# Combining the outputs of experts 16 to 29 as float32r parts instead of float32

### Which function is being tuned?

```python
router_logits = jax.nn.silu(hidden_states @ router_w1) @ router_w2
expert_probs = jax.nn.softmax(router_logits.transpose(0, 2, 1), axis=-1)
expert_weights, token_indices = jax.lax.top_k(expert_probs, cap)
expert_weights = expert_weights / (expert_weights.sum(-1, keepdims=True) + 1e-09)
expert_inputs = jax.vmap(lambda h, i: h[i])(hidden_states, token_indices)
gate = jax.nn.silu(jnp.einsum('becd,edf->becf', expert_inputs, w1))
value = jnp.einsum('becd,edf->becf', expert_inputs, w2)
expert_out = jnp.einsum('becf,efd->becd', gate * value, w3)
weighted = expert_out * expert_weights[..., None]

def combine(idx, vals):
    return jnp.zeros((s, d), vals.dtype).at[idx.reshape(-1)].add(vals.reshape(-1, d))
output = jax.vmap(combine)(token_indices, weighted)
```

### What does the change do?

For experts 16 to 29 (`SPLIT_END` is 30) the routing weight is moved out of GpSimd's matrix, which becomes zeros and ones in float32r. ScalarE takes the expert's output from PSUM with the weight times 0.5 as its scale and rounds it to float32r; VectorE computes what the rounding left, also float32r, and the two stand side by side as 256 columns of one matmul. So PSUM holds two sums for these experts, of the rounded parts and of the rests. VectorE adds both to x in four operations (`residual_most`). Experts 30 and 31 stay as they were, in float32; their sum is begun anew in the same banks, after those four operations. The two halves of the weighted outputs and the zero-one matrices take the buffers of the gather, `xn_hi`, `xn_lo` and `oh`, with a ring of four experts.

```diff
+        half_weight = sb("half_weight", [128, 2, E1])
+        SPLIT_END = 2 * E1 - 2
...
+        def weighted_of(e, part=slice(0, 2)):
+
+            ring = (xn_hi, xn_lo)[e % 2][:, 4 * (e // 2 % 2):4 * (e // 2 % 2) + 4, :]
+            return ring.rearrange("p (k w) d -> p k w d", k=2)[:, :, part, :]
+
+        def taken_of(e):
+
+            return oh[:, :, :, :].rearrange("p u e s -> p (u e s)")[:, 256 * (e % 4):256 * (e % 4) + 256]\
+                .rearrange("p (k t) -> p k t", k=2)
...
                 for k in range(2):
-                    ins = pool.tensor_scalar(ohw_of(e)[:, k, :], count[:, :], slot[:, h, 0, k, e % E1:e % E1 + 1],
-                                             slot[:, h, 1, k, e % E1:e % E1 + 1], ALU.is_equal, ALU.mult)
+                    at = slot[:, h, 0, k, e % E1:e % E1 + 1]
+                    if not E1 <= e < SPLIT_END:
+                        ins = pool.tensor_scalar(ohw_of(e)[:, k, :], count[:, :], at, slot[:, h, 1, k, e % E1:e % E1 + 1],
+                                                 ALU.is_equal, ALU.mult)
+                    else:
+                        ins = pool.tensor_scalar(taken_of(e)[:, k, :], count[:, :], at, None, ALU.is_equal)
...
-                if e >= E1 + 8:
-                    pool.wait_ge(Y.part, (e - 8 - E1) // 4 + 1)
+                if e == E1:
+                    pool.wait_ge(G.got, B)
+                if E1 + 4 <= e < SPLIT_END:
+                    pool.wait_ge(Y.part, (e - 4 - E1) // 4 + 1)
...
+                if h == 1:
+                    dve.tensor_scalar(half_weight[:, :, :].rearrange("p k e -> p (k e)"), bank[1 - h][:, 2 * E1:4 * E1], 0.5, None,
+                                      ALU.mult).then_inc(R.half, 1)
...
+            def residual_most(w):
+
+                dve.wait_ge(Y.part, 4)
+                after(dve, Y.most, 2 * w)
+                for k in range(2):
+                    part = x_all[:, HB + 4 * k:HB + 4 * k + 4, :]
+                    at = 256 * k + 128 * w
+                    dve.tensor_tensor(part, banks[:, 0:4, at:at + 128], part, ALU.add).then_inc(Y.most, 1)
+
+            def weighted_rest(e):
+
+                dve.wait_ge(X1.eo_hi, 2 * (e - E1) + 2)
+                for k in range(2):
+                    dve.scalar_tensor_tensor(weighted_of(e)[:, k, 1, :], bank[6 + e % 2][:, D * k:D * k + D],
+                                             half_weight[:, k, e - E1:e - E1 + 1],
+                                             weighted_of(e)[:, k, 0, :].bitcast(F32), ALU.mult, ALU.subtract).then_inc(X1.eo_lo, 1)
...
+                if E1 < e <= SPLIT_END:
+                    weighted_rest(e - 1)
+            residual_most(0)
+            residual_most(1)
+            dve.wait_ge(Y.most, 4)
             residual(1, 0)
             residual(1, 1)
...
+                if E1 <= e < SPLIT_END:
+                    act.wait_ge(R.half, 1)
+                    for k in range(2):
+                        act.activation(weighted_of(e)[:, k, 0, :], bank[6 + e % 2][:, D * k:D * k + D], ACT.Copy,
+                                       scale=half_weight[:, k, e - E1:e - E1 + 1]).then_inc(X1.eo_hi, 1)
+                    return
...
-                after(pe, X1.eo_sb, e - 1)
+                after(pe, X1.eo_sb, min(e - 1, E1))
+                after(pe, X1.eo_lo, 2 * (e - 1 - E1))
...
-                    mm = pe.matmul(bank[n][:, 128 * k:128 * k + 128], ohw_of(e)[rows, k, :], eo_of(e)[rows, k, :],
-                                   start=first, stop=last)
+                    if not E1 <= e < SPLIT_END:
+                        at = (128 if e < E1 else 256) * k
+                        mm = pe.matmul(bank[n][:, at:at + 128], ohw_of(e)[rows, k, :], eo_of(e)[rows, k, :],
+                                       start=first, stop=last)
+                    else:
+                        mm = pe.matmul(bank[n][:, 256 * k:256 * k + 256], taken_of(e)[rows, k, :],
+                                       weighted_of(e)[rows, k, :, :].rearrange("p w d -> p (w d)"), start=first, stop=last)
...
-                pe.wait_ge(X1.eo_sb, end)
+                if end <= SPLIT_END:
+                    pe.wait_ge(X1.eo_lo, 2 * (end - E1))
+                else:
+                    pe.wait_ge(X1.eo_sb, E1 + end - SPLIT_END)
+                    pe.wait_ge(Y.most, 4)
                 pe.wait_ge(X1.ohw, end)
                 after(pe, Y.x_new, 2)
                 for e in range(first, end):
                     for k in range(2):
-                        mm = combine(e, k, e == E1 and k == 0, e == 2 * E1 - 1 and k == 1)
+                        mm = combine(e, k, e in (E1, SPLIT_END) and k == 0, k == 1 and e in (SPLIT_END - 1, 2 * E1 - 1))
```

More of the change, by code:

```diff
@@ L262, in build_program @@
                             "exp rsum norm turned p_sb p_odd o o_sb proj x_new stats")
-        R = named(sem, "r", "wide count tok picks xn tr xT hid th h logit max ex step topx top turned slot")
+        R = named(sem, "r", "wide count tok picks xn tr xT hid th h logit max ex step topx top turned slot half")
         G = named(sem, "g", "hi lo told oh got xg")
-        X1 = named(sem, "x", "gv tanh a h eo eo_sb ohw")
-        Y = named(sem, "y", "part sum x_new stored")
+        X1 = named(sem, "x", "gv tanh a h eo eo_sb eo_hi eo_lo ohw")
+        Y = named(sem, "y", "part sum most x_new stored")
         def down_rows(n):
@@ L1041, in residual @@
                 part = x_all[:, HB * h + 4 * k:HB * h + 4 * k + 4, :]
-                dve.tensor_tensor(part, banks[:, 0:4, 128 * k:128 * k + 128], part, ALU.add).then_inc(Y.x_new, 1)
+                at = (128, 256)[h] * k
+                dve.tensor_tensor(part, banks[:, 0:4, at:at + 128], part, ALU.add).then_inc(Y.x_new, 1)
+            def residual_most(w):
[11 more added lines that the diff above has]
+                                             weighted_of(e)[:, k, 0, :].bitcast(F32), ALU.mult, ALU.subtract).then_inc(X1.eo_lo, 1)
             for e in range(2 * E1):
```

### What did one profiled run look like?

One profiled execution on the slowest core, in us unless ns is written; L12 is line 12 of the kernel. 1 busy time (PEld: TensorE's weight loads), 2 busy tenths in 40 slices (PEclk: granted clock), 3 DMA queues, 4 the chain that ended last, 5 costly groups with the idle time before them and its releaser, 6 DMA issues.

```text
span 504.3 us, 13570 instructions
## 1 busy us (share of the span) xinstructions
PE 477.5 (95%) x5109; PEld 376.4 (75%) x5113; DVE 357.4 (71%) x992; ACT 292.7 (58%) x1000; POOL 235.7 (47%) x331
## 2 busy tenths in 40 slices
PE   3999999999999999999999999799989999999996
PEld 2576666747678877888778777688757897899995
DVE  6788999787686668666686665857867779535553
ACT  3666656555676677666777657665674445513332
POOL 6664635145366554475544755233331990081430
PEclk9999999999999999999999999999999999999999
DMA  8900000000001110011000000022201200010001
GB/s 229 238 9 3 3 3 3 3 7 1 4 2 34 33 36 6 29 34 34 4 3 1 3 3 3 0 66 66 65 1 51 78 1 1 2 41 4 2 1 43
DMA packets 21872, 14.48 MB, mean 29 GB/s; under 512 B 5928, under 2 KB 21136, under 8 KB 21808
## 3 DMA queue, kind: packets, MB, share of 16 engines
q1 hardware_dynamic: 20704, 13.31, 9.9%
q10 hardware_dynamic: 1104, 0.30, 0.3%
HBM read 12.30 MB, written 1.05 MB: 26 GB/s over the span
## 4 chain that ended last, share of the span: by engine, by line
PE 69%; DVE 11%; issue 8%; POOL 5%; ACT 4%; DMA 1%; DVEq 0%; POOLq 0%
PE bank L1814 10%; PE bank L1758 6%; PE bank L1585 5%; PE bank L1823 5%; PE bank L1578 5%; PE bank L1565 5%; PE bank L1537 5%; PE bank L1490 5%; PE bank L1548 4%; PE bank L1557 4%; PE bank L1830 3%; POOL work L459 2%; ACT work L1184 2%; DVE work L792 2%; DVE negmax L782 2%
## 5 line engine op out<-in xcount | busy, mean ns | idle before, releaser
L497 POOL TENSOR_TENSOR work<-work,rsum 128x496 f32<-128x496 f32 x64 | 64.2, 1014 | 122.2 <-DVE rsum L798 122.2
L1184 ACT ACTIVATE work<-bank,negmax 128x124 f32<-128x124 f32 x256 | 90.4, 392 | 52.4 <-DVE ipa_s L784 52.3
L532 POOL TENSOR_SCALAR work<-work,slot 128x128 f32<-128x128 f32 x64 | 50.3, 801 | 44.6 <-DVE slot L873 25.7
L1184 ACT ACTIVATION_READ_ACCUMULATOR work<-bank,negmax 128x1 f32 x256 | 60.1, 235 | 0.0
L1814 PE MATMUL bank<-work 128*128 128x256 f32 x224 | 53.4, 381 | 0.0
L1333 ACT ACTIVATE work<-bank 128x256 f32<-128x256 f32 x64 | 24.6, 385 | 40.8 <-PE bank L1814 30.3
L1033 DVE SCALAR_TENSOR_TENSOR work<-work,bank 128x256 f32<-128x256 f32 x64 | 26.9, 420 | 28.7 <-ACT work L1333 28.3
L305 DVE TENSOR_TENSOR x_all<-bank,x_all 128x128 f32<-128x128 f32 x16 | 4.7, 292 | 56.8 <-PE bank L1758 54.8
L480 POOL TENSOR_TENSOR work<-work 128x512 f32<-128x512 f32 (+2 forms) x48 | 39.3, 818 | 11.8 <-DVE work L754 9.3
L629 DVE TENSOR_REDUCE work<-bank 128x8 bf16<-128x1024 f32 x32 | 39.0, 1220 | 7.6 <-PE bank L1375 7.2
L1814 PEld LDWEIGHTS bank<-work 128*128 128x128 f32 x224 | 40.3, 190 | 4.7 <-DVE work L1036 0.2
(11 more groups left out here) (199 smaller groups left out, 1104.0 us busy)
## 6 DMA issues: line engine op xcount, KB each, us to landing
work<-in_L_ffn_w_dram SPq DMA_DIRECT2D x42, 128.0 KB, 2.4
x_all<-in_x_dram SPq DMA_DIRECT2D x4, 256.0 KB, 5.9
out_dram<-x_all SPq DMA_DIRECT2D x4, 256.0 KB, 2.5
ctx_all<-in_ctx_dram SPq DMA_DIRECT2D x4, 192.0 KB, 6.0
ctx_all<-in_L_ffn_w_dram SPq DMA_DIRECT2D x6, 128.0 KB, 2.2
work<-in_L_xattn_Wq_dram SPq DMA_DIRECT2D x1, 512.0 KB, 6.5
work<-in_L_xattn_Wo_dram SPq DMA_DIRECT2D x1, 512.0 KB, 8.5
work<-in_L_ffn_We_dram SPq DMA_DIRECT2D x1, 512.0 KB, 6.6
```

The source lines that it names most:

```text
L497: pool.tensor_tensor(part, part, rsum1[:, b % 2, CH * n:CH * n + CH].unsqueeze(2).broadcast_to((128, CH, ORG)), ALU.mult).then_inc(Z.norm, 1)
L532: ins = pool.tensor_scalar(ohw_of(e)[:, k, :], count[:, :], slot[:, h, 0, k, e % E1:e % E1 + 1], slot[:, h, 1, k, e % E1:e % E1 + 1], ALU. ...
L1184: ins = act.activation(p1[:, b % 2, n, c, 0:ORG], blocks(bank[n])[:, c, 0:ORG], ACT.Exp, bias=negmax1[:, b % 2, h:h + 1], accum_out=sums1[ ...
```

### What were the times without the change?

| | us |
|---|---|
| median of 3 runs (lowest, highest) | 506.51 (506.22, 508.09) |
| the profiled execution | 506.04 |
| span of its profile | 504.3 |
| TensorE busy | 477.5 (95%) |
| VectorE busy | 357.4 (71%) |
| ScalarE busy | 292.7 (58%) |
| GpSimd busy | 235.7 (47%) |
| TensorE's granted clock | 1.00 |

### Faster or slower?

About level: a run takes 0.31% less time than it did.

The two kernels were run side by side, 20 times each. The kernel before took 507.59 us (506.22 to 508.52), the changed one 505.55 us (504.25 to 507.66). The ratio is 0.9969, with a 95% interval from 0.9957 to 0.998: the change saves 0.31%, or 1.6 us of the 506.51 that the prediction started from.

A forecast was written before the change was run, and what follows sets the result against it. The prediction took TensorE's back-to-back matmuls to bound the second half of the experts. From 506.51 us, 3.5 us gained less some 1.7 us for the end additions leaves 1.8 us: 504.8 us predicted, range 503.3 to 507.2.

The forecast's parts named there:

- What bounds the kernel there: Second half of the experts: TensorE's matmuls run back to back from 452 us on, with the combining matmuls on that chain.
- The gain of the parts: Combining of experts 16 to 29: each part falls from 2.00 to about 1.0 us, giving back 3.5 us in all.
- The feared case: Combining matmuls: loading float32r weights keeps a group at its old time, kernel about 507.8 us; no separate chance given.
- Why combining is cheaper: Combining matmuls: two float32 records become one float32r record of 256 columns, streaming in about 0.12 us, four row groups at once.
- The additions at the end: Before the last two experts' combining: waiting for VectorE's four additions of 0.65 to 0.69 us takes back some 1.7 us.
- The added work per expert: VectorE before each gating: two operations of about 0.29 us, 0.6 us, fit into 0.88 us of idle time.
- The feared other side: VectorE and ScalarE slack fails: each gating slips about 0.25 us, fourteen times; kernel about 508 us; no separate chance given.

### Why was the prediction right, and where one term was mis-sized?

The forecast was 504.8 us, a small gain within 0.5%. The ratio to the kernel before, 0.9969, puts the changed kernel at 504.9 us from the same start, 506.51; the median of its 20 runs was 505.55 us while the kernel before came out at 507.59 beside it. Its sum was 3.5 us gained less 1.7 us paid back, 1.8 us in all; measured were 2.97 less 1.39 and 0.02, 1.56 us. In what follows a part is the combining of four experts at once, and the half part that of experts 28 and 29. Point by point:

- **What bounds the kernel there.** The forecast said that TensorE's matmuls stand back to back in the second half of the experts, so that what combining saves is saved in the end. It held: in the changed kernel an expert's down products still take 0.89 us and its gate and up products 1.73 us, back to back, and the combining alone got shorter.
- **The gain of the parts: mis-sized.** The forecast halved a part, from 2.00 to 1.0 us, and the half part with it, for 3.5 us in all. Measured were 1.15 us and 0.68 us, a gain of 2.97 us. Only the cost per expert halved, from 0.45 to 0.235 us. A part also has a piece that does not depend on how many experts it combines, and the forecast halved it too: 2.00 - 4 x 0.45 = 0.20 us before and 1.15 - 4 x 0.235 = 0.21 us after. The kernel before showed it already, since combining two experts took 1.10 us and not 1.00, and combining the sixteen experts of the first half took 7.43 us, 0.23 more than 16 x 0.45. The feared case that loading float32r weights keeps a part at its old 2.00 us did not come. It was not VectorE's new work that kept the part at 1.15 us: with that work left out it took 1.15 us too. The trace shows the engine's weight loads idle for 0.33 us before the parts looked at, before and after the change, and the first down products after a part take 1.09 us instead of 0.89. They also take 1.09 us behind a group of matmuls of 32 weight columns, at 438.83 us of the kernel before. The Trainium skill, "TensorEngine Tiling (Array Packing)", Key Properties, says that changing the tiling mode drains the engine; by that rule each part pays at its start and its end, and the trace agrees, with about 0.2 us at either side. No run here changed the number of parts, so that cause is argued, not shown; that the piece is there, and is paid once in each part, is measured.
- **Why combining is cheaper: the right price, without its lower limit.** The forecast argued by columns: a float32r record of 512 columns in 0.23 us, so 256 in about 0.12, and four row groups at once. By that a record costs 29 ns and an expert's 8 records 0.23 us; 0.235 was measured. The argument holds only because 256 columns lie right at a limit that it did not name. With 128 float32r columns instead of 256 a part took 1.04 us, only 0.11 less, and a record 27.5 ns where its columns would need 14; with 256 columns read as float32 a part took 3.67 us and a record 54 ns. So the change won because the records went from 16 to 8 an expert while each still cost 28 to 29 ns; halving the columns once more won only 0.11 us a part. What the floor of about 28 ns is made of was not isolated. It is not the bare issue of records: in the first attention sixteen bf16 records on four row groups took 0.42 us where a single record lasts 0.22 by the mean, so (0.42 - 0.22) / 15 = 13 ns each. Their weight loads last 94 ns by the mean, those of the 32-bit types here 187 ns, twice as long, which speaks for the loads but does not show it. The Trainium skill, "TensorE: Matmul & The Clock Gate", LDWEIGHTS (loading the stationary operand), gives a load of 128 columns 128 / 1.2 = 107 ns whatever its number of rows, and an estimate by it, with four row groups at once, is 27 ns a record. The float32r run of 128 columns, at 27.5, agrees with that estimate; the bf16 records, at 13, do not, and the loads recorded here last 187 and 94 ns and not 107, so the measurements decide.
- **The additions at the end.** The forecast saw that the last two experts have to wait for four additions on VectorE, and put the price at 1.7 us. It was 1.39 us: with the additions and the wait for them left out, the stretch from the first half's combining to the last additions fell from 47.97 to 46.57 us and the gap vanished. The longer parts explain little of that miss, for they put off both sides of the wait: VectorE's last gating product by 3 x 0.15 = 0.45 us and TensorE's last down products by 0.45 + 0.08 = 0.53 us, which leaves 0.08 us. Another 0.1 us is that TensorE started 496.90 - 494.20 = 2.70 us behind that gating product, where the forecast had 2.8; the rest is rounding in the forecast's sum. That the end of the wait, forecast near 496.8, came at 496.90 is luck in part, as this trace entered the stretch 0.21 us earlier than that of the kernel before. The two misses, 0.53 us too much gained and 0.3 us too much paid back, partly cancel, and to that extent the good number is luck too.
- **The added work per expert.** The forecast put VectorE's two new operations at 0.6 us in a hole of 0.88 us. They took 0.61 us, 0.35 us each with some overlap, and with them left out the stretch was the same 47.97 us. The feared other side, a slip of each expert's gating, did not come, though VectorE's idle time right ahead of the gating products fell from 19.1 to 0.3 us from 452 us on.

The main cause of the measured outcome: 14 experts are combined with half the TensorE records at nearly the same price of a record (28 ns before, 29 after), which gives back 2.97 us on an engine that has no idle time there, and 1.39 us of that is lost again because TensorE stands still before the last two experts until VectorE has taken the first sum out of the banks. Without those additions and the wait for them 1.40 us come back.

### What carries over to other kernels?

Where small matmuls run on several row groups at once, price them by record and by column and take the larger: 32-bit records cost 27.5 to 29 ns each here up to 256 float32r columns, so the second 128 columns cost only 0.015 us per expert. Read a group's fixed piece from two sizes of it before scaling it; the two groups of two and of four experts, 1.10 and 2.00 us, would have given the 0.2 us. And where a sum is split off and its banks are used again, see whether taking out the first sum falls at the end: waiting for four additions of 0.67 us took back nearly half of what the split had won, 1.39 of 2.97 us.

### What did the runs show of the hardware that was not expected?

- A float32r matmul of only 128 columns on a 32-row group is hardly cheaper than one of 256: a part took 1.04 us with 128 columns and 1.15 us with 256.
- Reading the same bits as float32 instead of float32r took an expert's combining of 256 columns from 0.235 to 0.865 us: twice the records, and each at nearly twice the time.
- Runs of one kernel spread over more than the effect, 504.25 to 507.66 us for the changed one. The spread goes with the mean granted clock of a run (the share of full speed that TensorE was given): the eight runs at 0.994 took 506.43 to 507.66 us, the twelve at 0.996 or more 504.25 to 505.88.
- Of the traces, the kernel without the additions reached the first expert's products at 390.10 us and the changed kernel at 386.90, with the same work before. Its lag was 1.64 us at 320.57 us and 3.20 us at 327.88, and in between the granted clock fell to its lower level, 1.2 GHz, while TensorE was busy: it had stood idle for 1.46 us waiting for VectorE and then worked for about 1.6 us. From 323 to 325 us the granted clock was 0.50 there; one group of 16 matmul records took 2.08 us, and 1.16 in the changed kernel, whose clock stood at 1.00. The traces with half the columns and with float32 operands show the same fall, to 0.50 at 323 us. Why it fell in some executions and not in others stays open, for the changed kernel also stood idle for 1.45 us at that place. That is why a difference of 1.56 us was read from one stretch with the same two ends, where the changed kernel and the one without VectorE's rests agree to 0.01 us.
